# The first attention's operands in two lots of heads, units sooner, fillers in TensorE's last part, one table load less

## The chip, the cores and the metric

The kernel runs on the 8 cores of one Trainium2 chip, two dies of four cores. Each core computes for itself; nothing is sent between cores. The metric is the device time in microseconds of the slowest core. A core has five engines that run side by side and wait for each other by semaphores: TensorE (PE, matmul; its weight loads are PEld), VectorE (DVE), ScalarE (ACT), GpSimd (POOL) and SyncE (SP, which only issues DMAs here). ScalarE issues a few DMAs too.

## The reference

The input x is 4 sequences of 512 tokens with 128 features. What is computed, in short:

```
xn = layernorm(x)
s  = attention(xn)            # 16 heads of 8, keys and values through a latent of 32, softmax over all 512 tokens
f  = xn
6 times:
    t = shift(f)              # half of the features come from the token before
    q, k, v = t @ Wqkv        # 16 heads of 64
    q, k = rotary(l2norm(q) * qs), rotary(l2norm(k) * ks)
    f = local_attention(q, k, v) @ Wo + f      # windows of 32 tokens: each sees itself and the one before
    t = shift(f)
    a, gate = split(layernorm(t) @ W1 + b1)    # 341 hidden features
    f = (a * gelu(gate)) @ W2 + b2 + f
out = x + s * silu(f)
```

## The kernel before, in words

Two cores share a sequence. A core returns 288 tokens (NQ, 9 windows of 32) and computes 14 windows in the layers, because each layer looks one window further back. The features lie on the 128 partitions, the tokens along the free dimension.

**The order of the work.** Every engine has one written order, and an instruction that waits holds all behind it on its engine. First comes the normalisation and the operands of the first attention, then the first attention (s), then the six layers. The projections of the first layer's first item are made ahead of the attention, and its squares' sums (`norms`, L435) among the attention's first tiles.

**The operands of the first attention.** Queries and keys are split into three bf16 pieces each, so that a bf16 matmul over 96 rows gives a float32-like product. The keys are laid out by three DMAs (`keys`, L334), then copied by two more, `kst[24c:24c+24] <- kst[0:24]`, 384 KB each, all 16 heads at once (L349). The queries go through DRAM, and ScalarE loads them into `qst` by three DMAs of 216 KB (L814). TensorE waits for all five before its first tile. SP, behind its wait for the two key copies, issues the output weights of this attention, the weights of layer 0 and x.

**The first attention** goes over 4 groups of 4 heads. A group has 9 *tiles* (MT): scores of 128 query rows by 512 keys into one of three PSUM banks (`l0_tile`, L594); VectorE reduces each tile to its row maxima (L1182). When a group's nine are there, VectorE negates and splits them (`maxima`, L1137 to L1149: seven small steps, run two behind each tile of the next group), TensorE transposes them (`l0_maxima`, L606), VectorE copies the result to a row (L1156), and SP writes the row into `qst` by two DMAs (L359, L360). Only then can the group's *units* run: a unit (`l0_unit`, L616) is the scores of 256 keys by 288 queries of one head with the maximum already subtracted, in two PSUM banks; ScalarE takes its exponentials (L839); four units make a lot, and products with V follow (`l0_pv`, L633). There are 32 units. The list `turns` sets the order of the tiles; the transposes of group g - 1 come behind LATE = 5 tiles of group g. Units 0 to 15 are woven among the tiles of groups 2 and 3, units 16 to 31 follow the last tile. From unit 16 on, units use a third pair of banks, one that the tiles had; unit 18 waits until the last maxima are copied.

**The layers.** Each layer has two parts (windows up to 8, windows from 8), each part two items of 8 heads. The table ORDER writes the order of the steps on each engine. The last part is 11. At its end TensorE runs the last products (`outputs`, L466), the output projection, `centre_x`, `variance`, three `hidden` blocks, `down` and the closing transposes, each behind work of VectorE and ScalarE. ScalarE needs the gelu table for a part's gelu and loads the exp and log table behind it; behind the loop it loads the silu table.

**Names and engines of the trace.** A helper records most matmuls as L373; go by tiles: `kst,slab` is a score tile (qst lies in slab), `slab,kst` a unit, `temps 128*32` a product with V, `temps,const_sb` the squares' sums, `par_all,w_sb` the biases behind the attention, `xc,w_sb` a hidden block, `hid,w_sb` `down`. A float32 matmul stands as two MATMUL records.

Of the kernel before, what the change touches and what calls it, by code (L numbers as in the profile page):

```python
# [9 lines left out]
H = 16  # L10
# [76 lines left out]
def gated_stack_kernel(nc, x, wq0, wl0, wk0, wv0, vec0, wog0, qkv, wo, par, w1, w2,  # L87
# [5 lines left out]
    with ctx:  # L93
# [94 lines left out]
        def sems(name, n=2):  # L188
# [9 lines left out]
        a_scrq, a_k3, a_st, a_qst, a_s, a_mx, lr, a_mp, a_mt, a_mr = (  # L198
            sem(n) for n in ("a_scrq", "a_k3", "a_st", "a_qst", "a_s", "a_mx", "lr", "a_mp", "a_mt", "a_mr"))
        a_mrow = sems("a_mrow")  # L200
# [25 lines left out]
        LATE = 5  # L226
# [5 lines left out]
        def unit_banks(n):  # L232

            return bank(2 * (n % 2 if n < 16 else (n - 16) % 3), 2).rearrange("p (k t) -> p k t", k=2)
# [34 lines left out]
        def _(sp):  # L269
# [78 lines left out]
            for c in range(1, 3):  # L348
                sp.dma_start(kst[24 * c:24 * c + 24], kst[0:24]).then_inc(a_st, 16)  # L349
            sp.wait_ge(a_st, 32)  # L350
# [20 lines left out]
        def _(pe):  # L371
# [94 lines left out]
            def outputs(i, p, second):  # L466
                part, g, par, ka, qa, e = place(i)
                if p == 0:
                    pe.wait_ge(v_ev, i + 1)
                pe.wait_ge(pt_ok, 2 * i + p + 1)  # L470
                nq = e - qa
                out2 = bank(4 + p)[:, 0:64 * nq].rearrange("p (h t) -> p h t", h=2)
                for w in halves(qa, e, second):
                    front = not (w == ka and part % 2 == 0)
                    for half in range(0 if front else 1, 2):
                        c = 64 * (nq * p + w - qa) + 32 * half
                        for q in range(4):
                            r = slice(32 * q, 32 * q + 32)
                            o = mm(out2[r, :, W * (w - qa):W * (w - qa) + W], Pt[par][r, c:c + 32],
                                   V[g][r, w - 1 + half, 64 * p:64 * p + 64].rearrange("p (h c) -> p h c", h=2),  # L480
                                   start=half == 0 or not front, stop=half == 1)
                if second:
                    o.then_inc(o_mm, 1)

# [17 lines left out]
            def centre_x(part):  # L502
                _, qa, e = windows(part)
                pe.wait_ge(xf_lo, part + 1)
                pe.wait_ge(xf_hi, part + 1)
                need(pe, z_add, part)
                mm(bF[1][:, 0:(e - qa) * W], centre, xf[:, W * qa:W * e]).then_inc(c_mm, 1)

            def variance(part):
                _, qa, e = windows(part)  # L510
                pe.wait_ge(c_sq, part + 1)
                pe.wait_ge(y_add, part + 1)
                if part == 0:
                    pe.wait_ge(mean_ok, 2)
                mm(bF[0][:, 0:(e - qa) * W], mean_all[:], xsq[:, 0:(e - qa) * W]).then_inc(var_mm, 1)
# [14 lines left out]
            def hidden(part, j):  # L530
                _, qa, e = windows(part)
                n, layer = (e - qa) * W, part // 2
                if j == 0:
                    pe.wait_ge(hb_ok, 2 * layer + 2)
                pe.wait_ge(xn_ok, part + 1)
                if j == 2:
                    pe.wait_ge(h_ok[0], part + 1)
                m = 128 if j < HT else TAIL
                o = bF[j % 2]
                mm(o[0:m, 0:n], w1_sb[:, layer % 2, 128 * j:128 * j + m], xc[:, 0:n])  # L540
                mm(o[0:m, MAXT:MAXT + n], w1_sb[:, layer % 2, HID + 128 * j:HID + 128 * j + m], xc[:, 0:n]).then_inc(h_mm[j], 1)

            def down(part):
                _, qa, e = windows(part)
                n = (e - qa) * W
                for j in range(HN):
# [69 lines left out]
            def l0_unit(n):  # L616
# [7 lines left out]
                if n == 18:  # L624
                    pe.wait_ge(a_mr, 4)
                elif n >= 2:
                    pe.wait_ge(a_exp, n - 1 if n < 18 else n - 2)
# [28 lines left out]
            pe.wait_ge(a_st, 32)  # L656
            pe.wait_ge(a_qst, 48)
            pe.wait_ge(init_a, 5)
            for n in range(len(turns)):
                g, j = turns[n]  # L660
                if n == 3:
                    norms(0, 0)
                    norms(0, 1)
                if j == MT:
                    l0_maxima(n)
                else:
                    l0_tile(n)
                    if g >= 2 and j:
                        l0_weigh(8 * (g - 2) + j - 1)
            for n in range(16, 32):  # L670
# [10 lines left out]

            pe.wait_ge(f_p, 1)
# [5 lines left out]
        def _(act):  # L688
# [97 lines left out]
            def exp_table():  # L786
                act.preload_act_table_set("natural_log_exp_and_others")

# [3 lines left out]
            def exp_table_again(part):  # L792
                exp_table()
# [12 lines left out]
            end = dict(G=(gelu_table,), X=(exp_table_again,), g0=(gelu, 0), g1=(gelu, 1), g2=(gelu, 2))  # L806
# [5 lines left out]
            for c in range(3):  # L812
                src = scr_q[c]
                act.dma_start(qst[24 * c:24 * c + 24, :, :],  # L814
                              bass.AP(src.tensor, src.offset, [[H * NQ, 24], [1, H * NQ]])).then_inc(a_qst, 16)
# [33 lines left out]
            act.preload_act_table_set("silu_and_others")  # L849
# [4 lines left out]
        def _(v):  # L854
# [322 lines left out]
            for g in range(H // HG):  # L1177
                chain = maxima(g - 1) if g else iter(())
                for j in range(MT):
# [3 lines left out]
                    run(chain, 2)  # L1183
                    if g or j in (1, 3) or j >= 5:
# [190 lines left out]
```

## Time and profile before

| | us |
|---|---|
| median of 3 runs | 526.92 |
| the runs | 524.18, 527.16, 526.92 |
| the profiled execution | 524.9 |
| its slowest core's span (core 1) | 523.1 |
| first score tile, first unit, end of the attention on TensorE | 35.58, 54.71, 86.35 |

The page of the slowest core gives TensorE 424.6 us busy (81%), VectorE 364.9, ScalarE 273.5 and GpSimd 272.3. These are shares over all stages; a change in one stage is read from the timeline and the waits of that stage. A timeline row is start, duration, engine, line, operation, output and inputs, how many, and in brackets how long the engine was idle ahead of it and what ended that. The granted clock is the share of TensorE's full clock (2.4 GHz); 0.50 is the lower level, 1.2 GHz.

### The profile page before, as it was taken

What the parts mean: (1) busy time and instruction counts of PE and PEld (TensorE: products, weight loads), DVE (VectorE), ACT (ScalarE), POOL (GpSimd) and SP (SyncE); (2) the same over time, 40 slices, a digit from 0 to 9 for tenths busy, and PEclk for the clock granted to TensorE, in tenths of its full rate; (3) what the DMA queues carried; (4) which work ended last, traced back from release to release, by engine and by line L of the source; (5) the groups of instructions that cost most, each with busy time, mean ns of one, the idle gap of its engine ahead of it and who ended that gap; (6) DMA issues with size and microseconds to landing.
All of it is one profiled execution on the core that took longest, in us unless ns stands there. A gap on an engine that the chain in (4) does not pass through costs nothing.

```text
span 523.1 us, 20814 instructions; the slowest of 8 cores (512.7 to 523.1 us)
## 1 busy us (share of the span) xinstructions
PE 424.6 (81%) x8841; PEld 324.2 (62%) x8841; DVE 364.9 (70%) x870; ACT 273.5 (52%) x825; POOL 272.3 (52%) x183
## 2 busy tenths in 40 slices
PE   3736989788799898888988788878989798898874
PEld 1511335577677677676776676766768677686663
DVE  5558772957958859877869688687774877658533
ACT  3310465635665565574656656566554664546424
POOL 6342001739648738648367484664825757157410
PEclk9766599889999899998999999999987899878778
DMA  7761000111111111111111111111211121000000
GB/s 167 181 146 52 1 2 2 33 33 34 34 43 44 32 33 49 38 51 32 33 33 48 44 49 44 33 47 44 59 31 33 32 60 44 3 1 3 4 1 11
DMA packets 20087, 21.72 MB, mean 42 GB/s; under 512 B 1973, under 2 KB 18660, under 8 KB 19876
## 3 DMA queue, kind: packets, MB, share of 16 engines
q1 hardware_dynamic: 19888, 19.74, 13.8%
q8 instruction: 70, 1.15, 0.9%
q10 hardware_dynamic: 108, 0.66, 0.8%
q14 instruction: 21, 0.17, 0.1%
HBM read 18.67 MB, written 0.52 MB: 37 GB/s over the span
## 4 chain that ended last, share of the span: by engine, by line
issue 34%; POOL 21%; PE 21%; DVE 17%; DMA 4%; ACT 2%; SPq 0%; POOLq 0%; DVEq 0%; ACTq 0%
PE PS L373 20%; POOL temps L1229 8%; POOL oT L1257 4%; POOL kr L1238 4%; POOL qr L1238 3%; DVE temps L963 3%; DVE qr L954 2%; POOL weights L1248 2%; DVE kr L954 2%; DVE mx L1182 2%; DMA kst<-kst 2%; DMA kst<-oT 1%; DVE temps L993 1%; DVE xf L1038 1%; DVE xf L1040 1%
## 5 line engine op out<-in xcount | busy, mean ns | idle before, releaser
L1229 POOL TENSOR_TENSOR temps<-temps,rot_sb 128x768 f32<-128x768 f32 (+5 forms) x48 | 95.4, 1998 | 89.4 <-ACT temps L724 89.4
L747 ACT ACTIVATE temps<-temps,low 128x64 f32<-128x64 f32 x256 | 85.6, 339 | 39.2 <-DVE low L996 39.1
L373 PE MATMUL PS<-V,temps 32*32 32x64 f32 x4064 | 71.1, 221 | 18.0 <-DVE temps L1003 9.4
L373 PE MATMUL PS<-xa,slab 128*128 128x192 f32 (+5 forms) x384 | 78.8, 359 | 7.0 <-issue 3.4
L373 PEld LDWEIGHTS PS<-V,temps 32*32 32x32 f32 x4064 | 63.1, 109 | 30.3 <-issue 23.0
L724 ACT ACTIVATE temps<-PS,par_all 128x768 f32<-128x768 f32 (+5 forms) x48 | 41.9, 874 | 71.6 <-PE PS L373 67.2
L373 PEld LDWEIGHTS PS<-xa,slab 128*128 128x128 f32 x384 | 67.7, 210 | 12.6 <-issue 6.9
L1257 POOL TENSOR_TENSOR oT<-oT,rd_row 128x384 f32<-128x384 f32 (+4 forms) x48 | 50.3, 1052 | 24.4 <-DVE oT L1023 24.4
L1238 POOL TENSOR_TENSOR kr<-kr,temps 128x768 f32<-128x768 f32 (+5 forms) x24 | 41.9, 1746 | 38.5 <-DVE kr L954 31.1
L1248 POOL TENSOR_TENSOR weights<-rk_row,rn 128x768 f32<-128x768 f32 (+4 forms) x24 | 31.9, 1331 | 38.1 <-DVE rk_row L982 38.1
L954 DVE TENSOR_TENSOR qr<-temps,rot_sb 128x768 f32<-128x768 f32 (+5 forms) x24 | 32.9, 1372 | 23.2 <-ACT temps L724 23.2
L747 ACT ACTIVATION_READ_ACCUMULATOR temps<-temps,low 128x1 f32 x256 | 48.9, 191 | 0.0
L963 DVE STREAM_SHUFFLE temps<-temps 128x768 f32<-128x768 f32 (+5 forms) x48 | 47.9, 1001 | 0.0
L373 PE MATMUL PS<-oT,wo_sb 128*128 128x192 f32 (+4 forms) x192 | 37.4, 337 | 10.3 <-POOL oT L1257 10.2
L373 PE MATMUL PS<-slab,xa 128*32 128x128 f32 x1104 | 40.4, 289 | 4.2 <-ACT temps L732 4.2
L1238 POOL TENSOR_TENSOR qr<-qr,temps 128x768 f32<-128x768 f32 (+5 forms) x24 | 42.9, 1787 | 1.4 <-DVE temps L963 1.4
L373 PE MATMUL PS<-kr,qr 64*32 64x64 f32 (+1 forms) x2048 | 41.0, 226 | 2.6 <-issue 2.6
L373 PE MATMUL PS<-temps,const_sb 128*64 128x192 f32 (+5 forms) x384 | 38.6, 345 | 3.5 <-ACT temps L732 3.5
L373 PEld LDWEIGHTS PS<-kr,qr 64*32 64x32 f32 x2048 | 32.6, 111 | 10.8 <-issue 9.2
L373 PEld LDWEIGHTS PS<-oT,wo_sb 128*128 128x128 f32 x192 | 29.7, 195 | 14.5 <-POOL oT L1257 12.7
L373 PE MATMUL PS<-xc,w_sb 128*128 128x192 f32 (+9 forms) x144 | 28.5, 337 | 12.0 <-DVE hid L1078 8.9
L993 DVE TENSOR_TENSOR temps<-PS,weights 128x384 f32<-128x384 f32 (+4 forms) x48 | 24.4, 509 | 19.5 <-PE PS L373 17.0
(123 smaller groups left out, 694.2 us busy)
## 6 DMA issues: line engine op xcount, KB each, us to landing
slab<-qkv SPq DMA_DIRECT2D x40, 192.0 KB, 2.3
wo_sb<-wo SPq DMA_DIRECT2D x10, 256.0 KB, 3.0
w_sb<-w SPq DMA_DIRECT2D x6, 341.0 KB
slab<-qkv SPq DMA_DIRECT2D x1, 1536.0 KB, 11.3
rot_sb<-rot SPq DMA_DIRECT2D x1, 896.0 KB, 13.2
kst<-kst SPq DMA_DIRECT2D x2, 384.0 KB
w_sb<-w SPq DMA_DIRECT2D x6, 128.0 KB
slab<-scr_q ACTq DMA_DIRECT2D x3, 216.0 KB
```

The source lines that it names most:

```text
L373: return pe.matmul(o, l, r, start=start, stop=stop, **k)
L724: act.activation((qE, kE)[t][:, :, 0:n], src[:, :, 0:n], ACT.Identity, scale=scale(part // 2, t)).then_inc((q_ev, k_ev)[t], 1)
L747: n = act.activation(seg, seg, ACT.Exp, bias=low[:, par, p, w:w + 1], scale=-1.0, accum_out=psums[:, par, p, w:w + 1])
L954: v.tensor_tensor(dst, (qE, kE)[t][:, :, 0:n], rot_sb[:, 2 * t:2 * t + 1, W * ka:W * e].broadcast_to([128, GP, n]), ALU.mult).then_inc(cos ...
L963: v.stream_shuffle(a, a, SWAP).then_inc(sh_ok[t], 1)
L993: v.tensor_tensor(mine, bank(4 + p)[:, 0:64 * nq].rearrange("p (w c) -> p w c", c=64), weights[:, p, 0:nq, :], ALU.mult).then_inc(x_ok, 1)
L1038: v.tensor_tensor(xf[64:128, W * qa + 1:W * e + 1], bF[0][64:128, 0:n], xT[64:128, c:c + n], ALU.add).then_inc(yf if fix else xf_hi, 1)
L1182: v.tensor_reduce(mx0[:, g, j:j + 1], bank(4 + n % 3), AX.X, ALU.max).then_inc(a_mx, 1)
L1229: pool.tensor_tensor((uq, uk)[t][:, :, 0:n], (qE, kE)[t][:, :, 0:n], rot_sb[:, 2 * t + 1:2 * t + 2, W * ka:W * e].broadcast_to([128, GP, n ...
L1238: pool.tensor_tensor(r, r, (uq, uk)[t][:, :, 0:n], ALU.add).then_inc(r_ok[t], 1)
L1248: pool.tensor_tensor(weights[:, :, 0:nq, :], rows, rn[:, par, 0:2, qa - ka:e - ka].unsqueeze(3).broadcast_to([128, 2, nq, 2 * W]), ALU.mul ...
L1257: pool.tensor_tensor(a, a, rd_row[:, par, p, 0:nq].rearrange("p w c -> p (w c)").unsqueeze(1).broadcast_to([128, 2, W * nq]), ALU.mult).th ...
```

## The change

It changes four things.

1. **Two lots of heads.** The two key copies become four: heads 0 to 3 first, then 4 to 15, each lot with a semaphore. ScalarE's three query DMAs become six in the same way. TensorE waits for the first lot ahead of the first tile and for the second ahead of group 1. The squares' sums of the first item move from behind the third tile to ahead of the first wait.
2. **Units sooner.** LATE is 3. Units 0 to 2 go behind the last three tiles of group 1, units 3 to 18 among groups 2 and 3, 19 to 31 behind the last tile; the third pair of banks comes in at unit 20. VectorE runs the seven steps of `maxima` in one piece behind the next group's first tile, and the steps of the first item behind each of group 0's tiles but the first.
3. **Fillers.** In the last part `keep_busy` issues float32 matmuls of 256 columns, whose result nobody reads: two ahead of the last products, one ahead of `centre_x`, one ahead of `variance`, three ahead of the first hidden block, one ahead of `down`, two ahead of the closing transposes.
4. **A table load.** Behind the last part's gelu ScalarE loads the silu table at once; the load behind the loop goes.

```diff
@@ -195,9 +195,9 @@
...
             sem(n) for n in ("a_q", "a_lat", "a_latA", "a_k", "a_vmm", "a_v", "lo", "lo_k", "a_pq", "a_pk"))
-        a_scrq, a_k3, a_st, a_qst, a_s, a_mx, lr, a_mp, a_mt, a_mr = (
-            sem(n) for n in ("a_scrq", "a_k3", "a_st", "a_qst", "a_s", "a_mx", "lr", "a_mp", "a_mt", "a_mr"))
-        a_mrow = sems("a_mrow")
+        a_scrq, a_k3, a_s, a_mx, lr, a_mp, a_mt, a_mr = (
+            sem(n) for n in ("a_scrq", "a_k3", "a_s", "a_mx", "lr", "a_mp", "a_mt", "a_mr"))
+        a_mrow, a_st, a_qst = sems("a_mrow"), sems("a_st"), sems("a_qst")
         a_sT, a_exp, a_pv, a_raw, a_rT, a_den, a_rec, a_on, a_acc, a_out = (
@@ -223,7 +223,9 @@
...
-        LATE = 5
+        LATE = 3
+        LOTS = (slice(0, HG), slice(HG, H))
+        EARLY, THIRD = 3, 20
         turns = []
@@ -231,7 +233,7 @@
...
-            return bank(2 * (n % 2 if n < 16 else (n - 16) % 3), 2).rearrange("p (k t) -> p k t", k=2)
+            return bank(2 * (n % 2 if n < THIRD else (n - THIRD + 2) % 3), 2).rearrange("p (k t) -> p k t", k=2)
@@ -345,9 +347,11 @@
...
             sp.wait_ge(ones_k, 1)
-            for c in range(1, 3):
-                sp.dma_start(kst[24 * c:24 * c + 24], kst[0:24]).then_inc(a_st, 16)
-            sp.wait_ge(a_st, 32)
+            for lot, heads in enumerate(LOTS):
+                for c in range(1, 3):
+                    sp.dma_start(kst[24 * c:24 * c + 24, heads], kst[0:24, heads]).then_inc(a_st[lot], 16)
+            for lot in range(2):
+                sp.wait_ge(a_st[lot], 32)
             sp.dma_start(wog_sb[:], wog0.rearrange("p (g m) -> p g m", g=4)).then_inc(ld_wog, 16)
@@ -467,6 +471,9 @@
...
                     pe.wait_ge(v_ev, i + 1)
+                if (i, p, second) == (ITEMS - 1, 0, 0):
+                    pe.wait_ge(ss_tr, ITEMS)
+                    keep_busy(part, 2)
                 pe.wait_ge(pt_ok, 2 * i + p + 1)
@@ -481,6 +488,12 @@
...
                     o.then_inc(o_mm, 1)
+
+            def keep_busy(part, n):
+
+                if part == PARTS - 1:
+                    for _ in range(n):
+                        mm(bank(2)[:, 0:256], centre, const_sb[:, 0:256])
@@ -501,6 +514,7 @@
...
                 _, qa, e = windows(part)
+                keep_busy(part, 1)
                 pe.wait_ge(xf_lo, part + 1)
@@ -508,6 +522,7 @@
...
                 _, qa, e = windows(part)
+                keep_busy(part, 1)
                 pe.wait_ge(c_sq, part + 1)
@@ -532,6 +547,7 @@
...
                     pe.wait_ge(hb_ok, 2 * layer + 2)
+                keep_busy(part, 3 if j == 0 else 0)
                 pe.wait_ge(xn_ok, part + 1)
@@ -543,6 +559,7 @@
...
                 n = (e - qa) * W
+                keep_busy(part, 1)
                 for j in range(HN):
@@ -621,10 +638,10 @@
...
                     pe.wait_ge(ss_tr, 1)
-                if n == 18:
+                if n == THIRD:
                     pe.wait_ge(a_mr, 4)
                 elif n >= 2:
-                    pe.wait_ge(a_exp, n - 1 if n < 18 else n - 2)
+                    pe.wait_ge(a_exp, n - 1 if n < THIRD else n - 2)
                 for k in range(2):
@@ -653,21 +670,25 @@
...
             pe.wait_ge(a_k3, 48)
-            pe.wait_ge(a_st, 32)
-            pe.wait_ge(a_qst, 48)
+            for t in range(2):
+                norms(0, t)
+            pe.wait_ge(a_st[0], 32)
+            pe.wait_ge(a_qst[0], 48)
             pe.wait_ge(init_a, 5)
...
                 g, j = turns[n]
-                if n == 3:
-                    norms(0, 0)
-                    norms(0, 1)
+                if n == MT:
+                    pe.wait_ge(a_st[1], 32)
+                    pe.wait_ge(a_qst[1], 48)
                 if j == MT:
...
                     l0_tile(n)
-                    if g >= 2 and j:
-                        l0_weigh(8 * (g - 2) + j - 1)
-            for n in range(16, 32):
+                    if g == 1 and j >= MT - EARLY:
+                        l0_weigh(j - MT + EARLY)
+                    elif g >= 2 and j:
+                        l0_weigh(8 * (g - 2) + j - 1 + EARLY)
+            for n in range(16 + EARLY, 32):
                 l0_weigh(n)
@@ -679,6 +700,7 @@
...
+            keep_busy(PARTS - 1, 2)
             pe.wait_ge(f_p, 1)
@@ -783,14 +805,11 @@
...
-            def exp_table():
-                act.preload_act_table_set("natural_log_exp_and_others")
-
             def gelu_table(part):
...
-            def exp_table_again(part):
-                exp_table()
+            def table_behind_gelu(part):
+                act.preload_act_table_set("natural_log_exp_and_others" if part < PARTS - 1 else "silu_and_others")
@@ -803,16 +822,17 @@
...
             begin = dict(ce=(centred,), L=(deviations,))
-            end = dict(G=(gelu_table,), X=(exp_table_again,), g0=(gelu, 0), g1=(gelu, 1), g2=(gelu, 2))
+            end = dict(G=(gelu_table,), X=(table_behind_gelu,), g0=(gelu, 0), g1=(gelu, 1), g2=(gelu, 2))
...
             act.wait_ge(init_p, 2)
-            for c in range(3):
-                src = scr_q[c]
-                act.dma_start(qst[24 * c:24 * c + 24, :, :],
-                              bass.AP(src.tensor, src.offset, [[H * NQ, 24], [1, H * NQ]])).then_inc(a_qst, 16)
+            for lot, heads in enumerate(LOTS):
+                for c in range(3):
+                    src, n = scr_q[c], heads.stop - heads.start
+                    act.dma_start(qst[24 * c:24 * c + 24, heads, :],
+                                  bass.AP(src.tensor, src.offset + heads.start * NQ, [[H * NQ, 24], [1, n * NQ]])).then_inc(a_qst[lot], 16)
             squares(0, 0)
@@ -846,7 +866,6 @@
...
-            act.preload_act_table_set("silu_and_others")
             act.wait_ge(z_add, PARTS)
@@ -1175,13 +1194,13 @@
...
             for g in range(H // HG):
-                chain = maxima(g - 1) if g else iter(())
                 for j in range(MT):
...
                     v.tensor_reduce(mx0[:, g, j:j + 1], bank(4 + n % 3), AX.X, ALU.max).then_inc(a_mx, 1)
-                    run(chain, 2)
-                    if g or j in (1, 3) or j >= 5:
+                    if j == 0 and g:
+                        run(maxima(g - 1))
+                    elif g or j:
                         run(first, 1)
```

## Rows read from the trace of the kernel before

**Rows 1.** All cores: span in us and mean granted TensorE clock of each.

```profile
core 1: 523.1 us, clock 0.907
...
core 7: 512.7 us, clock 0.945
```

**Rows 2.** One line's instructions, L349 (the key copies): durations min/median/max ns.

```profile
L349 SPq DMA_DIRECT2D kst<-kst x2: 826/1546/2265, 26.7 to 27.6; - x2
```

**Rows 3.** Timeline (start us, us, engine, line), start of scoring and later squares' sums.

```profile
21.17 1.34 ACTq L814 DMA_DIRECT2D slab<-scr_q  x3
...
24.87 1.02 ACT L732 ACTIVATE temps<-PS 128x1024 f32<-128x1024 f32 x1
...
35.58 1.44 PE L373 MATMUL PS<-kst,slab 96*128 96x512 bf16 x3 [8.78 <-DMA kst<-kst]
...
100.66 2.81 PE L373 MATMUL PS<-temps,const_sb 128*64 128x256 f32 x16 [2.82 <-ACT temps L732]
```

**Rows 4.** Timeline of DVE, from the first maximum to the last group's negation.

```profile
36.20 1.29 DVE L1182 TENSOR_REDUCE mx<-PS 128x1 f32<-128x512 f32 x2 [6.40 <-PE PS L373]
...
40.82 0.69 DVE L1182 TENSOR_REDUCE mx<-PS 128x1 f32<-128x512 f32 x1 [1.54 <-PE PS L373]
...
47.40 1.29 DVE L1149 TENSOR_TENSOR mneg<-mneg,mpc 128x12 f32<-128x12 f32 x1
...
51.68 0.34 DVE L1156 COPY mrows<-PS 12x384 bf16<-12x384 bf16 x1
...
51.95 2.66 DVE L1182 TENSOR_REDUCE mx<-PS 128x1 f32<-128x512 f32 x4
...
71.95 0.17 DVE L1137 TENSOR_SCALAR mneg<-mx 128x8 f32<-128x8 f32 x1
...
73.11 0.17 DVE L1144 CAST mpc<-mneg 128x12 bf16<-128x12 f32 x1
```

**Rows 5.** Timeline of PE: the first unit, and the first work behind the attention.

```profile
54.71 0.66 PE L373 MATMUL PS<-slab,kst 96*128 96x288 bf16 x2 [0.51 <-DMA slab<-mrows]
...
86.35 1.36 PE L373 MATMUL PS<-par_all,w_sb 128*128 128x1 f32 x12
```

**Rows 6.** Windows, core 1: busy us of PE, PEld, DVE, ACT, POOL; clock; DMA.

```profile
35.50:54.70 19.20, 13.65 (x45) 3.87 (x45) 16.65 (x38) 0.46 (x2) 4.03 (x2) 0.59 0.27 76
...
54.70:62.70 8.00, 7.99 (x35) 3.08 (x35) 5.61 (x14) 4.55 (x7) 0.00 (x0) 0.50 0.00 1
...
504.40:511.20 6.80, 3.73 (x20) 2.84 (x18) 2.13 (x7) 2.06 (x4) 0.99 (x1) 1.00 0.00 0
...
511.20:514.70 3.50, 2.94 (x9) 2.72 (x10) 0.80 (x3) 0.76 (x3) 0.00 (x0) 0.51 0.00 0
```

**Rows 7.** Timeline of the last part; last row: eight matmuls of 256 columns.

```profile
498.54 5.34 PE L373 MATMUL PS<-V,temps 32*32 32x64 f32 x192 [1.84 <-DVE temps L1003]
...
507.77 0.59 PE L373 MATMUL PS<-xf,const_sb 128*128 128x192 f32 x2 [0.83 <-DVE xf L1040]
...
508.79 0.59 PE L373 MATMUL PS<-xsq,mean_all 128*128 128x192 f32 x2 [0.42 <-ACT xsq L760]
...
511.76 3.61 PE L373 MATMUL PS<-xc,w_sb 128*128 128x192 f32 x12 [2.38 <-DVE xc L1061]
...
516.41 1.21 PE L373 MATMUL PS<-hid,w_sb 128*128 128x192 f32 x6 [1.05 <-DVE hid L1078]
...
513.41 0.42 ACT L800 ACTIVATE hid<-PS,hbias 128x192 f32<-128x192 f32 x1 [1.88 <-PE PS L373]
...
517.13 1.28 ACT L849 ACT_TABLE_LOAD   x1
...
518.42 0.44 ACT L851 ACTIVATE temps<-xT 128x288 f32<-128x288 f32 x1
...
517.67 0.42 DVE L1098 SCALAR_TENSOR_TENSOR xT<-PS,par_all,xT 128x192 f32<-128x192 f32 x1 [1.40 <-PE PS L373]
...
87.57 3.70 PE L373 MATMUL PS<-xa,slab 128*128 128x256 f32 x16
```


## The prediction

> **What bounds the kernel now.** I read the cores first. The slowest is core 1 with 523.1 us; core 7 runs the same program in 512.7 [rows 1], so up to 10.4 us of the time is not in the program but in how long TensorE had its full clock on a core. The profiled execution took 524.9 us, 1.8 more than core 1's span and 2.0 less than the median of 526.92. Sums are made on core 1 and taken off the median.
>
> Then I read the chain of waits through the first 90 us, because most of the diff lies there, and from it the one line and the timelines it points to. Two copies that replicate the key operand are issued at 26.7 and 27.6 [rows 2]; TensorE, done with everything else, has waited 8.78 us for them when its first score tile starts at 35.58 [rows 3]. From there VectorE sets the pace: 15 maxima (36.20 to 51.68) until the first group's row is copied [rows 4], while TensorE's clock is 0.59 on the mean [rows 6]. The first unit starts at 54.71 on the landing of that row [rows 5]. From there TensorE itself is the bound: 7.99 us busy of 8.00 at clock 0.50, DVE 5.61 [rows 6]. The attention leaves TensorE at 86.35 [rows 5], and everything behind it follows in each engine's order. The last thing read is the last part, where TensorE idles 0.83, 0.42, 2.38 and 1.05 us in four places and its clock is 0.51 from 511.2 to 514.7 [rows 6, 7].
>
> **The lots: when the first tile can start.** SP issues four copies instead of two, the first two a quarter of the bytes (4 of 16 heads). The second issue begins at 27.6 as now [rows 2]. The two small row DMAs show what is not bytes: 51.68 + 0.34 to 54.71 is 2.7 us with two issues, so some 1.8 from the second issue on [rows 4, 5]. From the second issue to the landing, just ahead of 35.58, it is 7.9 us; 6.1 are then bytes, a quarter is 1.5, and the first lot lands at 27.6 + 1.8 + 1.5 = 30.9. ScalarE issues six query DMAs instead of three: three took 1.34 [rows 3], so the key squares, which end at 25.89 [rows 3], end at 27.2. The squares' sums, moved ahead of the wait, take TensorE 2.81 at full clock [rows 3] and end at 30.0: inside the wait, no longer among the tiles. If the first lot landed at once the start would be 30.0; if its second issue took 2.27 as the longer one does now [rows 2], 27.6 + 2.27 + 3.3 = 33.2. I take **31.0**, nearer to the row that separates bytes from the rest. The delayed second sine on POOL and shuffle on VectorE have cover: VectorE sat idle 6.40 us ahead of its first maximum [rows 4]. SP's waits for both lots hold the loads queued behind them (output weights, layer 0, x): those are used from the biases on, 50 us later, so the attention covers them; without it they would cost their landing. The rows' DMAs, which SP issues behind these loads, are wanted from 44 on (below), when the issues are long done.
>
> **From the first tile to the first unit.** Today 36.20 to 51.68 is 15.5 us: 15 maxima at 2.66 / 4 = 0.665 (10.0), a wait for the squares' sums of 1.54, a subtraction of 1.29 where a cast of the same small tile takes 0.17 (1.1 lost), and 2.9 left for the shuffle and small steps [rows 4]. The change needs 13 maxima (group 0's nine and four of group 1): 8.6. The 2.9 stays, the two losses go. The negated maxima now run in one piece: 71.95 to 73.28 is 1.3 us alone [rows 4], against some 0.7 when spread, so +0.6, and 0.3 for roots that now come in group 0. Sum 12.4. If the 1.1 comes back, because POOL's weights (the likely blocker, not shown by a wait) meet the subtraction again, 13.5; if the roots and the longer piece hide fully, 11.5. The first unit then starts at 31.0 + 0.62 + 12.4 + 3.03 (the row's copy and its DMAs) = 47.0, **7.7 sooner** than 54.71.
>
> **From the first unit to the end of the attention.** Nothing of units and products is removed. But 20 tiles, not 16, still lie behind the first unit; TensorE is the bound, so 4 x 0.48 (1.44 / 3 [rows 3]) = 1.9 come back. Units are also nearer to their rows: units 8 and 16 come three tiles behind the maximum that releases their copy, and TensorE meets the transposed maxima after two tiles rather than four. One such wait is at worst a whole landing, 2.7; at best nothing, since two tiles with units cover it. I take 0.8. The later third bank, two units after the last rows' copy as now, costs nothing while that cover holds. The attention ends 7.7 - 1.9 - 0.8 = **5.0 sooner**. All later work is ordered behind it, and the paced weight loads wait for the layers' own steps, so they move with it; were they late, SP's queue would take it back.
>
> **The last part.** A filler is a matmul of 256 columns; eight such took 3.70, so 0.46 at full clock [rows 7]. One in a gap of 0.83, one in 0.42, three (1.4) in 2.38, one in 1.05 and two ahead of the closing transposes: only the second is too long, costing 0.1. Two more stand ahead of the last products, where TensorE waits 1.84 for VectorE [rows 7]; at either clock (0.9 or 1.85) they end with that wait. At full clock, as in `down` (1.21 / 6 = 0.2 each [rows 7]), the first hidden block's four would take 0.8 instead of 1.65 (511.76 to the activation's start), the third some 0.3 less: 1.1. If the clock falls all the same, the fillers cost 0.1; if it holds beyond that stretch on a core that is slow to the end, the gain is more than double. I take **1.0**.
>
> **One table load less.** Silu starts at 518.42, right behind the second load (517.13 + 1.28) [rows 7]; its operand was there at 518.1 (517.67 + 0.42). Gain **0.3**, at least 0, since the one load left has 2 us of gating, `down` and addition over it.
> The Trainium skill, "ScalarE: Activation LUTs", What ACT_TABLE_LOAD costs, puts a switch at 2.66 us, 1.38 of it a drain behind the load. Here the next activation follows the load within 0.01 us [rows 7], so I go by the row; by that page the gain would be up to 1.7 and the time 519.2.
>
> **Sum.** 5.0 + 1.0 + 0.3 = 6.3: core 1 goes to 516.8 and the profiled execution to 518.6; off the median, **520.6 us**.
>
> **Rivals.** What this kernel's measurement can tell from no change is about 1%: 521.7 and 532.2 are the limits.
> - *The first lot lands no sooner.* If packets of both lots share the engines evenly, its end is the end of all, 35.5. Speaking for it: 7.9 us for both copies, and the query packets still moving then. Against: the copies are issued one behind the other, and the first is issued whole before the second starts. Then 4.5 come back: 525.1. Chance 0.10.
> The Trainium skill, "DMA: Bandwidth & Descriptors", Rules for kernel authors, speaks against splitting: two transfers to disjoint halves share the same engines, so it advises one. No run here shows it for heads.
> - *The fillers don't hold the clock.* For: it fell at 511.2 after 6.8 us in which TensorE was busy 3.73 [rows 6], and six fillers don't close every gap. Against: gaps of over a microsecond vanish. Then 1.1 + 0.1 is missing: 521.8. Chance 0.17.
> - *TensorE enters the units at full clock.* With the sums at full clock until 30.0 and tiles from 31.0 the long idle stretch is gone. Against: TensorE then waits on maxima for 12 us. In 54.7 to 62.7 it would no longer be the bound; DVE's 5.61 of 8.00 [rows 6] would, so 2.4 at most; I take 2.0: 518.6. Chance 0.15.
> The Trainium skill, "TensorE: Matmul & The Clock Gate", What's actually happening, says the throttled state is the default and activity releases it, which is what this rival needs; the falls after idle stretches [rows 6] agree.
> - *Slower: the clock falls in the layers.* The layers' steps are shifted against whatever makes the clock fall; core 1 already pays 10.4 more than core 7 at clock 0.907 to 0.945 [rows 1]. Should the slowest core pay as much again in the layers, 520.6 + 10.4 = 531.0. It makes the kernel slower once it exceeds 6.3 us, and beyond the limit from 11.6. Against: the eight cores are already eight draws, and the time is the worst of them. Chance 0.10.
>
> **The numbers.** My forecast has 0.48. Its own ends: start 1.0 sooner or 2.2 later, steps 0.9 less or 1.1 more, waits 0.8 less or 1.9 more, last part 1.5 more gain or 1.1 less; they don't all fall on one side, so 517 to 525. The range reaches to the third rival's low end and the first rival's upper one, 516 to 527, leaving out most of the last rival and tails. Faster than 521.7: two thirds of the forecast (0.32), under half of the fillers' rival (0.07), nine tenths of the full clock's (0.14): 0.53. Slower than 532.2: 0.4 of the last rival with a tail, 0.05. The rest is 0.42.
>
> **What will show it.** First tile at 31 and the squares' sums ending before it; first unit at 47, its releaser the row's DMA; biases on TensorE at 81.3 instead of 86.35; clock 1.00 from 504 to the end, hidden blocks in 2.7 instead of 3.6 us; one table load behind the last gelu and Silu released by the addition. It is wrong if the first tile starts after 33, if the 5 us at the biases are gone by the first layer's end, or if the clock's share in the layers moves by more than the 6 us looked for.

## The result

The changed kernel took 520.62 us (median of 18 runs, 515.12 to 532.69), the kernel before 526.15 beside it (18 runs): ratio 0.9889, 95% interval 0.9856 to 0.9922. That is 5.5 us; the prediction was 6.3 and 520.6. Times are medians of all runs, ratios, here and below, are of the fast runs alone, as some executions of either kernel fall into a slower state; the profiled one of the changed kernel was a long one, 525.32 us, with one core at 523.5:

```profile
core 0: 504.7 us, clock 0.959
core 1: 508.8 us, clock 0.949
...
core 4: 523.5 us, clock 0.922
```

Spans spread over 19 us, more than all that the change could give, so stages are compared and not spans. Core 1 again, TensorE's timeline (start, duration, engine, line, operation, output and inputs, count, idle time ahead and what ended it); these rows answer to [rows 3, 5]:

```profile
26.89 1.95 PE L377 MATMUL PS<-temps,const_sb 128*64 128x256 f32 x16
31.54 0.82 PE L377 MATMUL PS<-kst,slab 96*128 96x512 bf16 x3 [2.70 <-DMA kst<-kst]
...
48.20 0.66 PE L377 MATMUL PS<-slab,kst 96*128 96x288 bf16 x2 [1.57 <-DMA slab<-mrows]
...
84.29 1.36 PE L377 MATMUL PS<-par_all,w_sb 128*128 128x1 f32 x12
```

The first score tile starts at 31.54 instead of 35.58, behind the squares' sums; the first unit at 48.20 instead of 54.71; the biases at 84.29 instead of 86.35. So 4.0 us are won ahead of the tiles, 2.5 more on the way to the unit, and 4.5 of these 6.5 are lost again behind the unit. The windows of the same core (length; busy us of PE, PEld, DVE, ACT, POOL; granted clock; DMA) say at what clock:

```profile
31.50:48.20 16.70, 8.56 (x22) 1.71 (x23) 15.18 (x33) 0.46 (x2) 4.09 (x3) 0.58 0.45 114
48.20:61.50 13.30, 13.04 (x56) 4.36 (x56) 7.93 (x18) 6.26 (x10) 0.00 (x0) 0.50 0.00 1
61.50:84.30 22.80, 18.86 (x179) 6.67 (x175) 12.54 (x35) 14.53 (x26) 2.38 (x3) 1.00 0.01 2
490.00:508.00 18.00, 12.65 (x133) 9.89 (x122) 6.36 (x16) 5.38 (x9) 1.99 (x2) 1.00 0.04 9
```

Half clock from the first unit on for 13.3 us, in which TensorE is busy nearly throughout; full clock, 1.00, over the whole last part, where [rows 6] had a window at 0.51. The last part of core 1, TensorE and ScalarE, against [rows 7]:

```profile
498.58 1.57 PE L377 MATMUL PS<-xc,w_sb 128*128 128x192 f32 x8 [0.99 <-DVE xc L1080]
...
500.56 0.85 PE L377 MATMUL PS<-xc,w_sb 128*85 128x192 f32 x4 [0.41 <-DVE hid L1097]
...
501.88 1.28 ACT L812 ACT_TABLE_LOAD   x1
...
504.16 0.44 ACT L870 ACTIVATE temps<-xT 128x288 f32<-128x288 f32 x1 [0.99 <-DVE xT L1117]
505.15 0.53 PE L706 MATMUL PS<-const_sb,temps 128*96 128x128 f32 x3 [0.61 <-DVE temps L1218]
```

The hidden blocks run from 498.58 to 501.4 (2.8 instead of 3.6 us), one table load is left, and Silu is released by the addition.

### The profile page after: what moved, and what is told of

It reads as the page before. It is cut to its first block, busy times and chain, and to the rows that moved or that the text cites. A ratio compares the mean times of both kernels' runs of the same rounds, so it can differ in the third digit from the quotient of the medians.

```text
span 523.5 us, 20859 instructions; the slowest of 8 cores (504.7 to 523.5 us)
## 1 busy us (share of the span) xinstructions
PE 428.2 (82%) x8861; PEld 325.3 (62%) x8861; DVE 366.4 (70%) x870; ACT 272.1 (52%) x824; POOL 271.6 (52%) x183
## 4 chain that ended last, share of the span: by engine, by line
issue 35%; POOL 21%; PE 19%; DVE 18%; DMA 4%; ACT 1%; SPq 0%; POOLq 0%; DVEq 0%; ACTq 0%
PE PS L377 19%; POOL temps L1248 8%; POOL oT L1276 4%; POOL kr L1257 4%; POOL qr L1257 3%; DVE temps L982 3%; DVE qr L973 2%; POOL weights L1267 2%; DVE kr L973 2%; DVE mx L1200 2%; DMA kst<-oT 2%; DVE temps L1012 1%; DVE xf L1057 1%; DVE xf L1059 1%; DMA kst<-kst 1%
## 5 line engine op out<-in xcount | busy, mean ns | idle before, releaser
L377 PE MATMUL PS<-V,temps 32*32 32x64 f32 x4064 | 68.4, 218 | 17.6 <-DVE temps L1022 8.5
L377 PEld LDWEIGHTS PS<-V,temps 32*32 32x32 f32 x4064 | 61.1, 107 | 29.8 <-issue 20.1
L377 PE MATMUL PS<-oT,wo_sb 128*128 128x192 f32 (+4 forms) x192 | 36.0, 328 | 10.8 <-POOL oT L1276 10.7
L377 PE MATMUL PS<-kr,qr 64*32 64x64 f32 (+1 forms) x2048 | 42.5, 231 | 1.6 <-issue 1.6
L377 PE MATMUL PS<-slab,xa 128*32 128x128 f32 x1104 | 38.2, 279 | 5.3 <-ACT temps L754 5.2
L377 PEld LDWEIGHTS PS<-kr,qr 64*32 64x32 f32 x2048 | 33.8, 114 | 10.2 <-issue 8.8
L754 ACT ACTIVATE temps<-PS 128x768 f32<-128x768 f32 (+5 forms) x48 | 37.4, 778 | 1.6 <-issue 1.6
## 6 DMA issues: line engine op xcount, KB each, us to landing
rot_sb<-rot SPq DMA_DIRECT2D x1, 896.0 KB, 13.5
```

What stands on the lines that cost most here:

```text
L377: return pe.matmul(o, l, r, start=start, stop=stop, **k)
L754: act.activation((sqq, sqk)[t][:, :, 0:n], src[:, :, 0:n], ACT.Square).then_inc(sq_ok[t], 1)
```

## The experiments

All stage times below are means over the eight cores of a profiled execution, in us: first score tile; from there to the first unit; from there to the biases behind the attention; when the biases start; the layers, from there to the start of the last output projection; the last part, from there to the end of the closing transposes. The time is the median; the ratio is to the kernel before on the same chip.

| kernel | tile | to unit | to biases | biases at | layers | last part | time | ratio (95%) |
|---|---|---|---|---|---|---|---|---|
| before | 36.11 | 19.15 | 31.55 | 86.80 | 410.0 | 16.98 | 526.15 | |
| changed | 31.73 | 16.66 | 35.18 | 83.57 | 411.0 | 14.70 | 520.62 | 0.9889 (0.9856 to 0.9922) |
| changed, again | 32.00 | 16.68 | 35.24 | 83.92 | 411.4 | 15.03 | 518.08 | 0.9835 (0.975 to 0.9919) |
| no fillers | 32.16 | 16.72 | 35.08 | 83.95 | 408.4 | 16.87 | 521.94 | 0.9923 (0.9865 to 0.9982) |
| one lot | 36.08 | 16.89 | 35.27 | 88.24 | 413.0 | 14.69 | 524.59 | 1.0005 (0.9952 to 1.0057) |
| end alone | 36.52 | 19.13 | 31.48 | 87.12 | 411.8 | 15.21 | 523.03 | 0.9987 (0.9946 to 1.0028) |
| two loads | 31.51 | 16.73 | 35.05 | 83.29 | 410.4 | 15.00 | 519.22 (one run) | |
| lots, old order | 32.01 | 17.38 | 31.73 | 81.12 | 409.8 | 14.69 | 514.31 | 0.9838 (0.977 to 0.9906) |
| the same, again | 32.40 | 17.39 | 31.40 | 81.19 | 408.9 | 14.69 | 514.18 | 0.9753 (0.9691 to 0.9816) |
| no weaving | 31.93 | 17.12 | 33.11 | 82.16 | 407.7 | 15.03 | 515.44 | 0.9781 (0.9714 to 0.9848) |
| VectorE's old steps | 31.68 | 17.21 | 36.92 | 85.80 | 411.8 | 15.38 | 525.58 (one run) | |
| old order, long fillers | 34.76 | 19.69 | 30.04 | 84.49 | 409.6 | 15.22 | 520.34 | 0.9836 (0.9752 to 0.992) |
| old order, short fillers | 32.16 | 17.43 | 28.26 | 77.86 | 413.8 | 14.69 | 513.96 | 0.9706 (0.9613 to 0.9799) |
| changed, short fillers | 31.99 | 17.27 | 32.81 | 82.07 | 407.0 | 14.69 | 513.41 | 0.9766 (0.9665 to 0.9867) |

**No fillers.**

```
 def keep_busy(part, n):
-    if part == PARTS - 1:
+    if part == PARTS:
```

> The changed kernel without the fillers of the last part; first attention and table load as changed. Theory (the fillers hold TensorE's clock in the last part): from the start of the last output projection to the end of the closing transposes 16.1 to 17.8 us again, as on the eight cores of the kernel before, where the changed kernel has 14.7 on each; with a granted clock below 1.00 somewhere in that stretch; the whole 1.4 to 3.0 us above the changed kernel. Rival (the fillers only happened beside a clock that the shorter first attention moved): 14.7 us without them as well. Both expect the first attention unchanged: first tile at about 31.7, the layers' first biases at about 83.6.

The last part is back at 16.87, 15.7 to 17.7 on the cores. Core 2, TensorE's timeline and then the window over this part:

```profile
503.11 4.22 PE L377 MATMUL PS<-xc,w_sb 128*128 128x192 f32 x12 [2.38 <-DVE xc L1080]
...
508.38 2.26 PE L377 MATMUL PS<-hid,w_sb 128*128 128x192 f32 x6 [1.05 <-DVE hid L1097]
...
512.12 0.88 PE L706 MATMUL PS<-const_sb,temps 128*96 128x128 f32 x3 [1.48 <-DVE temps L1218]
```

```profile
494.60:512.20 17.60, 11.44 (x104) 9.08 (x94) 5.09 (x13) 5.38 (x9) 1.85 (x2) 0.69 0.00 0
```

Clock 0.69 over the part, and `down` in 2.26 where the full clock gives 1.22. The theory holds for the stage: the fillers hold the clock, worth 2.2 us on the mean core. The whole doesn't tell it: 0.9923 against 0.9889, with overlapping intervals.

**One lot.**

```
-LOTS = (slice(0, HG), slice(HG, H))
+LOTS = (slice(0, H),)
```

(the waits for the second lot go with it)

> All heads in one lot again, the order of units, the fillers and the table load as changed. Theory (the lots alone bring the first tile sooner): first tile back at about 36.1, the first unit 16.7 behind it at about 52.8, biases at 87 to 88, no sooner than in the kernel before (86.8); the whole about 4 us above the changed kernel. Rival (the queue or the load of the rows brings the first tile, not the smaller copy): first tile at about 32 and biases at about 83.6 with one lot too.

TensorE's timeline, core 1:

```profile
36.07 2.60 PE L376 MATMUL PS<-kst,slab 96*128 96x512 bf16 x5 [6.60 <-DMA kst<-kst]
```

The first tile is back at 36.08, the biases come at 88.24, and the whole is the kernel before's. The lots bring the first tile, 4.1 to 4.4 us. And without them the new order is a loss: biases 1.4 later than before, fillers and table load only making up for it.

**The end alone**: the kernel before with the fillers and without the second table load.

```
+def keep_busy(part, n):
+    if part == PARTS - 1:
+        for _ in range(n):
+            mm(bank(2)[:, 0:256], centre, const_sb[:, 0:256])
...
-            act.preload_act_table_set("silu_and_others")
```

> The kernel before with the fillers of the last part and the table load taken out, its first attention as it was. Theory (the end's gain stands on its own): last output projection to the end of the closing transposes 14.7 us on all cores, biases at about 86.8, the whole 1.4 to 3.0 us below the kernel before, some 524. Rival (a chip that has worked at a higher clock ahead of the end has none left, or the fillers need what the first attention saved): 16 us or more on some cores.

14.69 on four cores, 15.4 and 16.05 on two each, where the theory had 14.7 on all; no half clock there on any. What the other four lack is in the window of core 6:

```profile
500.00:517.00 17.00, 14.64 (x113) 11.40 (x101) 5.49 (x15) 5.38 (x9) 1.99 (x2) 0.81 0.00 1
```

A granted clock of 0.81, with which the same work takes 16.05. That two cores reach the rival's 16 doesn't speak for its reason, a first attention left as it was: the changed kernel, run again below, has 16.05 and 16.06 on two cores at 0.81 as well. The stage gained 1.8; the whole, 1.1 below before, isn't told from no change by its interval.

**Two loads.**

```
-act.preload_act_table_set("natural_log_exp_and_others" if part < PARTS - 1 else "silu_and_others")
+act.preload_act_table_set("natural_log_exp_and_others")
...
+act.preload_act_table_set("silu_and_others")
```

> The changed kernel with the second table load of the last part back (that of the exponentials, then that of Silu). Theory (two loads of 1.28 take 2.57 from the last Gelu, where the down projection and the addition let Silu start 2.29 behind it): Silu starts right behind the second load, 0.28 later than in the changed kernel, and the closing transposes end 0.3 later, 15.0 behind the start of the last output projection instead of 14.7. Rival (the loads are hidden, as ScalarE waits for the addition anyway): 14.7.

15.00 on every core, against 14.69. ScalarE, core 1:

```profile
501.70 1.28 ACT L812 ACT_TABLE_LOAD   x1
502.99 1.28 ACT L869 ACT_TABLE_LOAD   x1
504.28 0.44 ACT L871 ACTIVATE temps<-xT 128x288 f32<-128x288 f32 x1
```

Silu stands right behind the second load. The load is worth 0.30, as the sum had it.

**The lots with the old order.**

```
-LATE = 3
+LATE = 5
-EARLY, THIRD = 3, 20
+EARLY, THIRD = 0, 18
...
+chain = maxima(g - 1) if g else iter(())
...
-if j == 0 and g:
-    run(maxima(g - 1))
-elif g or j:
+run(chain, 2)
+if g or j in (1, 3) or j >= 5:
     run(first, 1)
```

> The operands in two lots of heads stay, and so do fillers and table load; the order of tiles, units and VectorE's steps in the first attention goes back to that of the kernel before. Theory of the prediction (the new order is worth its part, 3.6 us less ahead of the first unit against 2.7 us more behind it): first tile 31.7, first unit about 50.9 (the old 19.2 behind the first tile), biases about 82.5 (the old 31.6 behind the first unit), against 83.6 for the changed kernel if the 2.7 were all. Rival A (the new order gives back more than it gains, because its units run at half clock with waits for copies between them): biases at 82.5 or sooner, 1 us or more ahead of the changed kernel. Rival B (the new order is what makes it short): biases at 84.5 or later.

Rival A, and more: biases at 81.12, 2.4 ahead of the changed kernel. The first unit is only 0.7 later behind the first tile (17.38 against 16.66), not the 2.5 that separate the changed kernel from the one before, and the units take 31.73 instead of 35.18. Once more, with the changed kernel on the same chip:

> The changed kernel once more, beside the next three on the same chip. All theories expect first tile 31.8, first unit 16.7 behind it, biases at 83.6, last output projection to the end of the closing transposes 14.7 on every core, and some 520 for the whole.

> The two lots, fillers and table load of the change with the old order of the first attention, once more. Theory (the new order costs 2.4 us at the attention's end, as the first run of this kernel showed: biases at 81.2 against 83.6): the same stage times again and a whole 2 to 3 us below the changed kernel, some 517.5. Rival (its 514.3 was more than the stage and lies in something else that the order moves): 514 again, 6 us below the changed kernel, with the layers between biases and last part shorter too.

The stages repeat: 81.19 against 83.92. The whole is 3.9 apart in medians on this chip. By the two pairs of ratios it is 0.5% and 0.8%, some 2.7 and 4.3 us, with intervals that overlap, so that nothing beyond the stage's 2.7 is shown. The layers, 408.9 against 411.4, need no order for it: six cores of the changed kernel had a granted clock of 0.81 for 91 to 160 us of them, none of the old order's (what that goes with stands below, at the layers). What TensorE waits for in core 1 behind the first unit, the changed kernel first (the longest, 1.6, of its first row lies ahead of the first unit, as does the third row of the other):

```profile
PE PS L377 <- DMA slab<-mrows: 2.1, 2, 1.6
PE PS L628 <- DVE mpc L1163: 1.9, 3, 1.2
PE PS L377 <- ACT V L712: 1.4, 2, 0.7
PE PS L377 <- DVE mx L1200: 0.2, 1, 0.2
```

```profile
PE PS L377 <- ACT V L712: 1.4, 2, 0.7
PE PS L628 <- DVE mpc L1163: 1.3, 1, 1.3
PE PS L377 <- DMA slab<-mrows: 0.5, 1, 0.5
PE PS L377 <- DVE mrows L1175: 0.2, 1, 0.2
```

4.0 us of waits in the one, 2.9 in the other: with the transposes three tiles behind a group, TensorE meets them before VectorE has split the maxima (mpc) all three times, with five only the last time, when no tile is left.

**No weaving, and VectorE's old steps.** Two halves of the order put back, each alone: units begin in the third group (EARLY 0, THIRD 18) with transposes and VectorE as changed; and VectorE's steps as before, with units and transposes as changed.

> The changed kernel with the transposes of the maxima still behind three tiles and VectorE's new order of steps, but with no unit among the second group's tiles (units begin in the third group, as before). Theory (the weaving is what costs: it puts tiles behind the first unit, 0.48 each, and makes the units wait for copies): first unit 17.0 to 17.6 behind the first tile, 31.5 to 32 from there to the biases, which come at 81 to 81.5. Rival (VectorE's order is what costs, the copies of the maxima in one stretch holding tiles back): unit to biases 34 or more, biases at 83 to 84.

> The changed kernel with only VectorE's steps put back (the maxima's splitting two steps behind each tile's maximum); the units stay woven into the second group and the transposes behind three tiles. Theory (of the 3.6 us that the new order takes from first unit to biases, some 2 are the weaving and the rest VectorE's one stretch): 33.5 to 34 from first unit to biases. Rival (it is the weaving and the early transposes that cost, whatever VectorE's order): 35.2 as in the changed kernel, and the first unit no sooner than 16.7 behind the first tile.

Both theories miss. Without the weaving 33.11 behind the unit, between the two: the weaving costs some 2.1 there, the early transposes (with VectorE's one stretch) the other 1.4 to 1.7. The weaving's part is tiles and half clock, not waits: behind the unit TensorE waits 4.5 us in core 1 without it and 4.0 with it. With VectorE's old steps it gets worse, 36.92, though faster was expected: the splitting then ends later, and the transposes wait for it. The row for mpc in core 1 (1.9 in the changed kernel), without weaving and then with VectorE's old steps:

```profile
PE PS L628 <- DVE mpc L1163: 2.9, 3, 1.3
```

```profile
PE PS L628 <- DVE mpc L1163: 3.7, 3, 1.4
```

So VectorE's one stretch was the right partner of early transposes, and it is the early transposes and the weaving that cost.

**Fillers in the first attention, old order.** The other part of the stage is the clock: half from 31 to 35 us on until 54 to 62 in the runs so far with two lots.

```
+pe.wait_ge(v_ev, 1)
+hold(*12 * [256])              # ahead of the first tile
...
+if g == 0: hold(*8 * [256])    # ahead of the first transposes
...
+if g <= 1: hold(256, 64)       # behind a tile
```

> The two lots with the old order, and fillers in the first attention as well: 12 of 256 columns ahead of the first tile, 8 ahead of the first transposes, 256 and 64 columns behind each tile of the first two groups. Theory (TensorE's half clock, from 32 to 34 until 57 to 61 in all runs so far, is what the attention still loses, and fillers can hold the full clock as they do in the last part): clock 1.00 through the scoring and units, biases 2 to 4 us sooner than with the old order alone (81.2), at 77 to 79. Rival (VectorE's maxima pace the scoring, so the clock is worth nothing there, and fillers at half clock delay tiles by 320 columns each): half clock as long as without them, first unit 1 to 3 us later, biases at 82 to 84.

Both in part: full clock through the units on five cores, 29.2 from unit to biases on those, but the scoring 2.3 longer and the first tile 2.4 later. TensorE, core 1:

```profile
29.23 5.45 PE L377 MATMUL PS<-const_sb 128*128 128x256 f32 x24
34.51 0.38 PE L377 MATMUL PS<-kst,slab 96*128 96x512 bf16 x1
34.73 0.76 PE L377 MATMUL PS<-const_sb 128*128 128x256 f32 x4
```

Twelve fillers took 5.45 us, and two behind a tile made tiles 0.82 apart, where VectorE's maxima come every 0.67. Shorter ones, `hold(*4 * [256])` twice and `hold(128)` behind a tile:

> The two lots with the old order again, with fillers of the size that the last run asks for (there 256 columns took 0.43 us at full clock, and 12 of them put the first tile 2.5 us off and 320 behind each tile made TensorE the pace): 4 of 256 ahead of the first tile, 4 ahead of the first transposes, 128 behind each tile of the first two groups. Theory (the clock can be held without TensorE becoming the pace): clock 1.00 from 30 us to the biases on most cores, first tile 32.2, first unit 17.4 behind it, 29.2 to 30 from there to the biases, which come at 79 to 79.5; the whole some 2 us below the old order alone (514.2). Rival (too little to hold it): half clock from 33 on, tiles 0.2 us apart more, first unit at 52 or later and biases at 83 or later.

Windows of core 1, first tile to first unit, and from there to the biases:

```profile
31.40:48.50 17.10, 13.11 (x74) 8.84 (x72) 16.50 (x40) 0.46 (x2) 5.05 (x3) 1.00 0.33 94
48.50:76.70 28.20, 24.75 (x223) 9.20 (x223) 17.15 (x48) 19.99 (x35) 2.38 (x3) 1.00 0.01 2
```

Clock 1.00 throughout; tiles and first unit as without fillers; 28.26 instead of 31.40 behind the unit on every core, less than the theory's 29.2 to 30. The attention ends at 77.86, 8.9 before the kernel before. The whole, 513.96, shows it only as a ratio: 0.9706, against 0.9753 for the old order alone, with overlapping intervals; four cores of its profiled execution had the clock of 0.81 in the layers (413.8). This is the version with the best ratio here.

**The changed order with short fillers**, and three of 256 columns ahead of the first unit.

> The changed kernel, its order of tiles and units too, with fillers of the same sizes in the first attention (4 of 256 columns ahead of the first tile and ahead of the first transposes, 128 behind each tile up to the first unit, 3 of 256 in the wait ahead of that unit). With them the old order took 17.1 to 17.4 from first tile to first unit and 28.3 from there to the biases, which came at 77.9. Theory (the woven order loses by its waits for the splitting of the maxima, 4.0 of waits behind the first unit against 2.7, and by three tiles moved there, which cost half as much at full clock): first unit 16.3 to 16.7 behind the first tile, 30.0 to 30.5 from there to the biases, which come at 78.5 to 79.5. Rival (the half clock alone made the new order lose): biases at 77.5 or sooner.

Neither: biases at 82.07, later than the theory had. Its waits behind the first unit, core 1 (0.3 of the second row lies ahead):

```profile
PE PS L628 <- DVE mpc L1175: 2.7, 3, 1.2
PE PS L377 <- DMA slab<-mrows: 1.4, 3, 0.6
PE PS L377 <- ACT V L724: 1.4, 2, 0.7
PE PS L377 <- DVE mx L1212: 0.4, 2, 0.2
```

5.6 us, against 3.1 with the old order and fillers. A TensorE at full clock only comes sooner to VectorE's splitting and to the rows' DMAs. So the new order loses no less at full clock: 4.1 us behind the unit on the four cores that kept it there (32.3 against 28.26; the other four had 3.4 to 6.8 us of half clock), where without fillers it loses 3.5 to 3.8.

## Why the prediction was right, and where it was not

That the time came out at the forecast is luck. Two terms missed in opposite directions, and the kernel before, from whose median of 526.92 the 6.3 were taken, came out at 526.15 beside the changed one.

- **The lots.** Predicted 31.0, measured 31.54 on core 1; 4.4 on the mean of cores where 4.6 was looked for. The working (an issue, a fixed part, a quarter of the bytes) gave 30.9 for the landing, 0.6 too soon on core 1; the cores start between 30.7 and 33.6. The rival that the first lot lands no sooner fell with the first tile, and the one-lot run showed that the lots bring it. The squares' sums ended at 28.8 and not at 30.0: they took 1.95, as the row read for them, 2.81 "at full clock", had a granted clock of 1.00 only until 101.6 and 0.50 behind it. The start didn't hang on them. The Trainium skill, "DMA: Bandwidth & Descriptors", Rules for kernel authors, advises against two transfers to disjoint partition halves, as they share the engines. Here the lots part the heads, not the partitions, and the first quarter was worth having ahead of the rest: 36.08 against 31.7.
- **From the first tile to the first unit.** Predicted 16.05, measured 16.66. The 12.4 became 13.2 (first maximum to the row's copy), close to the bound of 13.5 that stood for "the 1.1 comes back". It came back twice, in core 1's timeline:

```profile
34.61 2.34 POOL L1257 TENSOR_TENSOR kr<-kr,temps 128x1024 f32<-128x1024 f32 x1 [3.04 <-DVE temps L982]
35.89 1.10 DVE L995 TENSOR_SCALAR root_a<-ss_t 128x32 f32<-128x32 f32 x1
...
40.50 1.69 POOL L1267 TENSOR_TENSOR weights<-rk_row,rn 128x896 f32<-128x896 f32 x1 [3.55 <-DVE rk_row L1001]
41.52 0.69 DVE L1156 TENSOR_SCALAR mneg<-mx 128x8 f32<-128x8 f32 x1
```

  Each small step of VectorE ends within 0.05 us of GpSimd's (36.99 and 36.95, 42.21 and 42.19) and takes 0.69 to 1.10 where its like takes 0.17. And of the gain on the way to the unit the order was owed little: with the lots and the sums moved the old order takes 17.4, not 19.15.
- **From the first unit to the end.** This step failed. Predicted +2.7, measured +3.6 on the mean and +4.5 on core 1. The step took TensorE's clock to move with the units, and it doesn't: the unit starts 6.5 sooner on core 1, the clock rises 2.6 sooner (61.5 against 64.1), so that the half clock behind the unit lasts 13.3 us instead of 9.3; on the mean of the cores 11.2 instead of 9.1. What that costs, the cores show: in the five runs with the changed order and no fillers there, the stage takes 34.1 us on the core with 8.7 us of half clock in it and 37.4 on the one with 17.4, 0.4 for each us. Where the half clock lasts 9.3 us in both, the order costs 2.7, as forecast: core 7 of the changed kernel's second profiled execution, and core 1 of the kernel before, in windows from the first unit to the biases:

```profile
48.00:82.36 34.36, 30.17 (x231) 10.74 (x231) 20.27 (x53) 20.64 (x35) 2.38 (x3) 0.86 0.01 2
```

```profile
54.71:86.35 31.64, 28.72 (x223) 10.37 (x223) 17.77 (x49) 20.20 (x35) 2.39 (x3) 0.85 0.01 2
```

  TensorE is busy 1.5 longer, where the four tiles were put at 1.9. The waits, "I take 0.8", are 1.3: 4.0 on core 1, as on that core 7, and 2.7 in the kernel before (a row of 0.5 left out lies ahead of the unit):

```profile
PE PS L611 <- DVE mpc L1144: 1.3, 1, 1.3
PE PS L373 <- ACT V L690: 1.2, 2, 0.7
...
PE PS L373 <- DVE mrows L1156: 0.2, 1, 0.2
```

  The rest is the clock, by an estimate from these figures: 3.9 us more of half clock at 0.4 are 1.6 on core 1, which makes 4.3; 2.1 us more are 0.8 on the mean, which makes 3.5. The attention ended 2.1 sooner on core 1 and 3.2 on the mean, not 5.0, and the order itself costs 2.4 to 2.7 instead of bringing 0.4 (3.1 ahead of the unit less 2.7).
- **The last part.** Predicted 1.3 with the table load. Core 1, on which it was worked out, gained 1.43. But core 1 had the clock down only from 511.2 to 514.7 there; five others had it down for 8 to 12 us of the part, and the mean gain is 2.28. The term was mis-sized by being read on one core; the text's "more than double" came on three of the eight cores, without the table load's 0.3, and nearly double on two more.
- **The layers.** Nothing of the change was expected there. Mean 410.0 before, 411.0 after, 403.8 to 421.4 on the cores. Windows of the same 400 us in the changed kernel, core 4 and then core 0:

```profile
85.00:485.00 400.00, 339.33 (x7888) 277.09 (x7887) 292.91 (x693) 224.13 (x725) 237.20 (x157) 0.94 0.13 36
```

```profile
85.00:485.00 400.00, 337.92 (x8304) 275.09 (x8306) 302.71 (x719) 234.46 (x762) 244.02 (x162) 0.98 0.12 36
```

  At 0.94 core 4 gets through fewer matmuls; its layers take 421.4 against 403.8, with half clock for 55 and for 17 us of them. That holds beyond this run: a straight fit over the 112 cores of the fourteen traces gives 400 us of layers, 0.33 more for each us at a granted clock of 0.50 and 0.04 for each at 0.81, with which the cores agree to 1.6 us or so. What the slower rival described is there on this one core of this one execution; the median doesn't show it. What makes the clock fall in the layers wasn't tried.
- **Full clock in the units.** It did not come with the change, as forecast against that rival, but its price of 2.0 was low: 3.1 with the old order.

So 3.2 + 2.3 = 5.5 of stages, and 5.5 between the medians, which leaves out the layers, 1.0 longer in this profiled execution. With the attention's 5.0 the fillers' surplus would have made it 7.3.

## What to carry to other kernels

A change made of several parts that wins can hold a part that loses: here the reordering, which taking it out alone showed. When work is moved ahead, ask what does not move with it: VectorE's steps that the moved work waits for, and the clock. Fillers pay where the engine waits anyway, sized from the durations of the trace, and read on all cores.

## What was not expected of the hardware

- Besides 0.50 and 1.00 there is a granted clock of 0.81, for up to 320 us of an execution, on two cores of a die and not the other two, or on all four. The last part takes 16.05 instead of 14.69 where it lies wholly in such a stretch; in the layers 100 us of it go with some 4 us.
- With the short fillers in the old order the half clock of the first attention, 24 to 27 us without them on the same order, was left on no core for more than 7 us.
- VectorE's small steps that end with an instruction of GpSimd (above). The Trainium skill, "SBUF — State Buffer", SBUF: two separate sides, calls the ports that the two share an exclusive lock held for a whole instruction. The common ends agree; whether these steps are of the kinds that it names no run here shows.
